# A graph network kernel: first loads issued by a second queue, and a new order of the first steps

**Profile.** The page is one execution under the profiler, slowest core; times in us unless marked ns, Lnnn a source line. Parts: engine busy times, 40 slices in busy tenths (PEclk is TensorE's granted clock), DMA queues, the critical chain, the costliest instruction groups (busy, mean ns, idle before and its releaser), DMA issues.

```text
span 386.0 us, 5005 instructions; the slowest of 8 cores (377.4 to 386.0 us)
## 1 busy us (share of the span) xinstructions
PE 345.2 (89%) x1727; PEld 300.5 (78%) x1727; DVE 275.9 (71%) x513; ACT 169.1 (44%) x277; POOL 162.7 (42%) x135
## 2 busy tenths in 40 slices
PE   4699989979899999999999889789999999999840
PEld 1588778879788888899978678579888888899730
DVE  3468687858739678469869978757869565865697
ACT  2645374465353245344644443544472221353650
POOL 3531646532253350810783686361073362330180
PEclk9699989999899999999999989999999999999995
DMA  6998886576441275775053986859602725040024
GB/s 186 212 161 139 141 216 173 121 168 114 85 88 42 83 168 178 182 141 82 1 79 72 177 163 128 170 141 152 149 0 83 209 82 159 10 155 14 3 82 163
DMA packets 127608, 46.99 MB, mean 122 GB/s; under 512 B 85536, under 2 KB 122912, under 8 KB 127360
## 3 DMA queue, kind: packets, MB, share of 16 engines
q1 hardware_dynamic: 90128, 28.45, 35.1%
q10 hardware_dynamic: 37456, 18.22, 18.8%
HBM read 35.95 MB, written 8.13 MB: 114 GB/s over the span
## 4 chain that ended last, share of the span: by engine, by line
PE 52%; DMA 14%; DVE 10%; ACT 9%; POOL 9%; issue 4%; ACTq 1%; SPq 0%; DVEq 0%; POOLq 0%
PE pm L792 31%; PE pu L916 7%; DMA side<-in_L_gnn_W_left_dram 6%; PE pm L916 6%; POOL rows L703 5%; DMA side<-in_L_gnn_W_right_dram 5%; PE pu L885 3%; POOL wr L734 2%; ACT wr L1023 2%; PE pc L916 2%; DMA ebd<-us 2%; PE pc L940 2%; DVE rows L1191 1%; ACT wl L1013 1%; ACT hl L1072 1%
## 5 line engine op out<-in xcount | busy, mean ns | idle before, releaser
L792 PE MATMUL pm<-ht,wr 128*128 128x512 f32 x828 | 196.2, 394 | 5.3 <-DVE gt L1131 5.2
L792 PEld LDWEIGHTS pm<-ht,wr 128*128 128x128 f32 x828 | 155.9, 190 | 39.3 <-DVE gt L1131 7.0
L703 POOL TENSOR_TENSOR rows<-rows 128x384 f32<-128x384 f32 x44 | 48.2, 1116 | 63.8 <-DVE ht L1131 56.0
L734 POOL TENSOR_TENSOR wr<-side,wr 128x768 fp32r<-128x768 f32 x24 | 48.4, 2017 | 61.5 <-ACT wr L1023 61.2
L1131 DVE TENSOR_TENSOR gt<-pm,gt 128x512 fp32r<-128x512 f32 x48 | 32.5, 686 | 37.2 <-ACT gt L1032 37.0
L1023 ACT CAST wr<-side 128x768 fp32r<-128x768 f32 x40 | 33.2, 834 | 55.6 <-DMA side<-in_L_gnn_W_left_dram 20.6
L1032 ACT CAST gt<-pm 128x512 fp32r<-128x512 f32 x48 | 27.7, 585 | 65.5 <-PE pm L792 51.6
L753 POOL TENSOR_TENSOR hs<-rows,hs 128x768 fp32r<-128x768 f32 x16 | 30.2, 1904 | 15.7 <-ACT hs L991 15.6
L723 POOL TENSOR_TENSOR col<-col,powers 128x1 f32<-128x1 f32 x16 | 11.5, 724 | 45.6 <-DVE col L1328 26.3
L916 PE MATMUL pu<-wl,hs 128*128 128x384 f32 x144 | 28.4, 351 | 2.5 <-ACT side L1059 2.5
L885 PEld LDWEIGHTS pu<-gt,ht 128*128 128x128 f32 x192 | 26.6, 198 | 4.1 <-DVE gt L1131 2.9
(11 more groups left out here) (134 smaller groups left out, 457.8 us busy)
## 6 DMA issues: line engine op xcount, KB each, us to landing
side<-in_L_gnn_W_left_dram ACTq DMA_DIRECT2D x19, 384.0 KB, 4.7
side<-in_L_gnn_W_right_dram ACTq DMA_DIRECT2D x19, 384.0 KB, 5.2
side<-in_x_dram SPq DMA_DIRECT2D x13, 384.0 KB, 4.4
h_dram<-side SPq DMA_DIRECT2D x12, 384.0 KB, 3.7
rows<-h_dram SPq DMA_DIRECT2D x48, 96.0 KB, 4.5
rows<-in_L_gnn_W_lin_dram SPq DMA_DIRECT2D x40, 96.0 KB, 5.2
rows<-in_L_gnn_W_right_dram ACTq DMA_DIRECT2D x4, 384.0 KB, 4.1
out_dram<-side SPq DMA_DIRECT2D x4, 384.0 KB, 2.7
```

Source lines behind the costliest of these rows:

```text
L703: return nc.gpsimd.tensor_tensor(dst, a, b, op).then_inc(made, 1)
L734: nc.gpsimd.tensor_tensor(slot[:, LO], raw_side(n), slot[:, HI].bitcast(F32), ALU.subtract).then_inc(v_split, 1)
L792: last = nc.tensor.matmul(pm[:, k % M_BANKS, t0 * P:t1 * P], wr[:, k % RING, a, kc, :], ht[:, kc, t0:t1, b, :], start=(kc == 0 and n == 0) ...
```

**Old kernel.**

- time, median of 3: 391.08 us (387.97 to 415.85)
- the profiled execution: its time, its span on the slowest core: 387.83 us, 386.0 us
- spans of the 8 cores: 377.4 to 386.0 us
- busy: TensorE, VectorE, ScalarE, GpSimd: 89%, 71%, 44%, 42%
- the chain of work that ended last, by engine: TensorE 52%, DMA 14%, VectorE 10%, ScalarE 9%, GpSimd 9%
- first two of 40 slices: TensorE busy, granted clock, DMA share (tenths): 4 and 6, 9 and 6, 6 and 9

**Reference program.**

```python
h = jnp.maximum(_layernorm(x, axis=-1), 0.0)       # x: (128, 64, 768), float32
for l in range(2):
    m_left  = jnp.einsum('bsh,oh->bso', h, W_left[l])
    m_right = jnp.einsum('bsh,oh->bso', h, W_right[l])
    u_left  = jnp.einsum('bih,bjh->bij', h, m_left) / temper
    u_right = jnp.einsum('bih,bjh->bij', h, m_right) / temper
    u = u_left * adj_tri + u_left * diag_mask + u_right * jnp.swapaxes(adj_tri, 1, 2)
    delta_exp_u = jnp.exp(u) * adj
    attention = delta_exp_u / (jnp.sum(delta_exp_u, axis=2, keepdims=True) + 1e-10)
    h_lin = jnp.einsum('bsh,oh->bso', h, W_lin[l]) + b_lin[l]
    ctx = jnp.matmul(attention, h_lin)
    h = jax.nn.relu(_layer_norm(ctx, ln_a[l], ln_b[l]))
return x + h
```

**Change tried.** ScalarE's queue issues the loads of tile 1 of x and of weight side 0 as its first two instructions; SyncE no longer issues these. SyncE goes from tile 0 to tile 2, tile 3 and side 1. The first row of the first steps has a new order: tile 0's normalisation comes ahead of the cast of side 0 (V.0), tile 1's column work ahead of the split of side 0 (VS.0), VD.3 ahead of V.2, and N.3.1 ahead of VD.4. The warm-up has 8 matmuls ahead of tile 0's transposes, 7 behind them and 1 behind tile 1's, where it had 9, none and 2.

```diff
--- before.py
+++ after.py
@@ -46,7 +46,7 @@
 
 SHARED_TILES = 2
 
-WARM_UP = (9, 2)
+WARM_UP = (8, 7, 1)
 
 LOW_ON_VECTOR = ((3, 5, 7, 11,), (0, 2, 3, 4, 5, 9, 10,), (2, 3, 4, 5,), (3, 5, 7,))
 
@@ -94,8 +94,8 @@
 
 
 FIRST_STEPS = """
-    X.0.1 V.0 N.0.1 VS.0 VD.2 X.1.1 N.1.1 V.1 X.2.1 VS.1 VS.2 P.0 P.1 M.0.0.2 V.2 VD.3 N.2.1 WL.0 X.3.1 M.1.0.2 VD.4
-    N.3.1 X.0.2 X.1.2 P.2 P.3 M.0.2.4 VS.3 V.3 VS.4 M.1.2.4 WL.1 V.4 VD.5 WT.0 VS.6 WBL.0 WA.0 WB.0 SA.0 VD.6 M.2.0.4
+    X.0.1 N.0.1 X.1.1 P.0 N.1.1 V.0 VS.0 P.1 VD.2 M.0.0.2 X.2.1 N.2.1 V.1 VS.1 VD.3 V.2 VS.2 WL.0 X.3.1 M.1.0.2 N.3.1
+    VD.4 X.0.2 X.1.2 P.2 P.3 M.0.2.4 VS.3 V.3 VS.4 M.1.2.4 WL.1 V.4 VD.5 WT.0 VS.6 WBL.0 WA.0 WB.0 SA.0 VD.6 M.2.0.4
     WL.2 VS.5 V.5 WC.0 S.0 VD.7 WCL.0 M.3.0.4 V.6 R.0 VD.8 R.1 V.7 VS.8 VS.9 VD.9 VS.10 SL.0 VS.7 WT.1 M.4.0.4 WB.1
     WBL.1 V.8 M.5.0.4 N.0.2 N.1.2 A WA.1 XL.2.2 SY.0 VD.10 V.9 S.1 M.6.0.4 WC.1 WCL.1 R.2 R.3 XL.3.2 VD.11 M.7.0.4 S.2
     RL.0 V.10 SA.1 M.8.0.4 WT.2 VD.12 X.2.2 X.3.2 SX.0 V.11 WB.2 M.9.0.4 N.2.2 VS.11 VD.13 WBL.2 V.12 N.3.2 RL.1 VS.12
@@ -548,10 +548,10 @@
                 at = slice(half * HALF, (half + 1) * HALF)
                 sp.dma_start(row_slot(0, 0)[:, at], tile_rows(x_rows, 0, 0)[:, at]).then_inc(loaded, 16)
             for t in range(4):
-                if t > 0:
+                if t > 1:
                     load_rows(0, t)
-                if t in (1, 3):
-                    load_side(sp, t // 2)
+                if t == 3:
+                    load_side(sp, 1)
             load_adjacency(0, 0)
 
             def walk(G, steps):
@@ -841,8 +841,8 @@
                                 last = nc.tensor.transpose(p_bank(t, half)[:, j * P:(j + 1) * P],
                                                            row[:, kc * P:(kc + 1) * P], ident)
                             last.then_inc(c_full, 1)
-                        if t == 1:
-                            keep_busy(WARM_UP[1])
+                        if t < 2:
+                            keep_busy(WARM_UP[1 + t])
                     elif kind == "M":
 
 
@@ -948,6 +948,8 @@
 
         @block.scalar
         def _(act):
+            act.dma_start(row_slot(0, 1), x_rows[P:2 * P, :]).then_inc(x_loaded[1], 16)
+            load_side(act, 0)
             act.wait_ge(const_ready, 10)
             for slot in range(3):
                 for part in (HI, LO):
```

**Effect.** New time over old: 1.0137, so slower.

| | before | after |
|---|---|---|
| time, median of 6 runs each | 387.72 us | 393.10 us (391.88 to 394.64) |
| ratio to before, 95% interval | | 1.0137 [1.0084, 1.0190] |
| the profiled execution: its time, its span on the slowest core | 387.83 us, 386.0 us | 393.09 us, 391.4 us |
| busy: TensorE, VectorE, ScalarE, GpSimd | 89%, 71%, 44%, 42% | 88%, 73%, 43%, 42% |
| the chain by engine: TensorE, DMA, VectorE, GpSimd, ScalarE | 52%, 14%, 10%, 9%, 9% | 49%, 11%, 13%, 11%, 10% |

The kernel became slower by 1.4%, 5.4 us. The runs of before that stand beside it have a median of 387.72 us, against the 391.08 us of the first three; the ratio leaves disturbed runs of both kernels out.

A forecast was written before the change was run, and what follows sets the result against it. The prediction took the first 50 us to be bound by rounds of weight loads, not TensorE. Its terms summed to minus 0 to 3 us of 391, likeliest minus 2, giving 389 us, range 384 to 394.

The forecast's parts named there:

- Tile 1's transposes come 2 to 3 us earlier: Start of the kernel: tile 1's transposes were to come 2 to 3 us earlier, but off the chain.
- Side 0 is cast near 10 us and the third side issued near 12.5: Weight loads: side 0 cast after both normalisations, near 10 us; its successor issued near 12.5 us, against 12.26.
- The transfer meets DMA engines that are full either way, and if side 0 lands earlier, 1 to 2 us come off: Third side's load: DMA engines full with or without the change; 1 to 2 us less if side 0 lands earlier.
- Tile 3's column step follows the third side's split, so that side's landing counts: Tile 3's column step still follows the third side's split, 1.84 us from 19.11, so when that side lands counts.
- The fifth side's issue moves 1.5 us back, into slack: Fifth side's issue, at 20.99 us, was to move behind tile 3's normalisation, about 1.5 us later, into slack.
- The first products run at a higher clock: First products on TensorE: at a higher clock and 3 to 5 us earlier, but not on the chain.
- The way to the other side that had been named: Third and fifth sides both start 1 to 2 us later, every later round follows, and the kernel takes 395 us.

**Why the prediction was wrong.**

The forecast was 389 us, 2 us less than the first median of before; measured were 393.1 us, 1.4% more than before. That 393.1 lies between the 384 and 394 that were given is luck: the range was laid around a gain on 391.08, while the median of before in all six runs was 387.72, and the change went the other way.

The main cause is the new order of the first steps. With the order alone, the loads and the warm-up left as before, the kernel took 392.2 us, against 387.4 for the kernel before beside it, ratio 1.0154 [1.0104, 1.0203]. In this kernel the third weight side is late, and GpSimd's column step for tile 3 stands behind the split of that side (the subtraction that makes its low part), as it did before; so tile 3 was normalised 3.0 us later with the order alone and 5.3 us later with the whole change (24.68 and 26.94 against 21.67 us, medians of the cores like all that follow unless it says otherwise), and the first full product was copied out by ScalarE (evacuated) 3.9 and 6.2 us later. From there the shift stays: the first matmul of the first group is 6.2 us later in the changed kernel and the span 5.8 us. With three steps of the order-alone kernel moved, so that tile 3's column step and normalisation come ahead of the third side's split and cast and the fifth side's issue behind tile 3's transposes, it took 388.8 us, against 387.8 beside it, ratio 1.0004 [0.9969, 1.0040], although the third side was as late as before that edit.

In the whole change the path to tile 3 is longer than that, and this the forecast didn't have at all. VectorE takes tile 2's statistics only at 17.06 us instead of 12.74, behind the low parts of tile 1; tile 2's normalisation follows, and now stands ahead of the cast of side 1, which comes at 20.30 instead of 13.79. The fourth side's issue waits for the split of side 1, and the third side's cast stands behind that issue. On six of the eight cores this, and not the third side's load, was the last wait. With the cast put ahead of that issue, it came 1.1 us earlier and the load was the last wait on six cores: the two ends lie close together.

Point by point:

- *Tile 1's transposes come 2 to 3 us earlier.* With the order alone they did, at 11.42 against 13.93 us; in the whole change they came later, at 14.71. There tile 0 lands later: on the slowest cores the second half's statistics started at 7.63 us, held by its load, while before both halves ran back to back from 3.97. And tile 1 now follows tile 0: the low parts of tile 0 stand ahead of tile 1's shift on VectorE; those wait for ScalarE's copies, which wait for tile 0's transposes. The seven warm-up matmuls held tile 1's transposes a little too: with the old warm-up in the changed kernel they began at 14.13.
- *Side 0 is cast near 10 us and the third side issued near 12.5.* This is the step that failed. They came at 13.82 and 16.55 us. The prediction had the cast behind both normalisations, but put nothing down for what tile 1's normalisation now waits for: tile 0's transposes, copies and low parts, all ahead of tile 1's shift. With the order alone tile 1 was normalised at 10.34 and the cast ran 1.9 us late (11.28 against 9.40); in the whole change tile 0 was normalised at 9.04 instead of the 6.18 of the order alone, tile 1 at 12.89, and the cast was 4.4 us late. Side 0's cast had not been late: before, it ran at 9.40 us as soon as the side landed.
- *The transfer meets DMA engines that are full either way, and if side 0 lands earlier, 1 to 2 us come off.* The first half held with the order alone (a DMA share of 0.99 from 15 to 20 us, 0.98 before), but from the issue of the third side to its cast it took 7.20 us instead of 5.96: the later issue was passed on whole, and more. In the changed kernel the share fell to 0.65; the 6.91 us from issue to cast contain the wait for side 1's split, and without that wait it was 5.70. The 1 to 2 us did come off with the second queue alone, where the third side was cast at 16.50 instead of 18.11 us, and the time stayed the same, ratio 1.0009 [0.9979, 1.0039].
- *Tile 3's column step follows the third side's split, so that side's landing counts.* The first half was right, and it carried the loss, as the run with tile 3's steps moved ahead shows. The landing counted with the order alone, on all eight cores; in the whole change it was the last wait on two.
- *The fifth side's issue moves 1.5 us back, into slack.* It moved by 6.1 us (20.89 to 26.94), with tile 3's normalisation ahead of it. Its cast still followed the second evacuation by 0.5 us in both kernels, so it did have slack; only the size was off.
- *The first products run at a higher clock.* They did on the slowest cores: it was full from 10 to 20 us, where it had been 0.68 and 0.64. But TensorE was busy only 2.30 of the 5 us after 20, the clock fell to 0.50 from 25 to 30 us, and there tile 3's transposes and the product behind them are on the chain: from the first of these transposes to the first evacuation 5.3 us (28.62 to 33.94) against 4.2 (22.78 to 26.99). So the lower clock may have cost about 1.1 us of the 6.2, an estimate from these two cores. With the old warm-up in the changed kernel the clock from 25 to 30 us was 0.90 instead of 0.66 and the first evacuation 0.8 us earlier, but the time showed nothing of it (1.0153).

The way to the other side that had been named, the third and fifth sides late by 1 to 2 us and every later round with them, happened in its first half: they were issued 4.4 and 6.1 us late. Late sides alone weren't the price, though: with tile 3's steps moved ahead, in the order-alone kernel, the two were still issued 1.9 and 3.2 us later than before, and at most 0.4% was left of the loss. The new queue and the new warm-up by themselves aren't the cause: the queue alone gave a ratio of 1.0009 [0.9979, 1.0039], and the changed kernel with the old warm-up 1.0153 [1.0111, 1.0194]. In the profiled executions the whole change is 1.4 us longer in span than the order alone (387.95 against 386.60); the timed runs, 1.0137 and 1.0154 with overlapping intervals, don't resolve it. Putting the third side's cast back ahead of the fourth's issue brought nothing that the time shows (1.0153).

What stays open: that the late issue of the third side alone, in the old order, would cost as much. Moving that issue back in the kernel before shifted it by 1.1 us only, and the ratio of 1.0022 [0.9989, 1.0054] can't tell. The run with tile 3's steps moved ahead moved three steps together, and which of them it needs wasn't tried; nor was the same edit in the kernel with the second queue and the new warm-up, where the path is the longer one through tile 2 and side 1.

**What to carry to other kernels.**

A step moved in a common order takes on the waits of all that then stands ahead of it, so before moving steps, write down for each engine what stands ahead of every step on the chain, and what those wait for. Here, with the order alone, tile 1's transposes came 2.5 us earlier, and the cast of side 0, put behind tile 1's normalisation, 1.9 us later; it was the cast that counted. Work that needs no weights (tile 3's column step) shouldn't stand behind a step that waits for a weight load: with that step and the normalisation moved ahead, the third side's lateness of 1.9 us cost at most 0.4%.

**What the runs showed of the hardware that wasn't expected.**

A second queue brought the first bytes earlier, but hardly more of them. As medians of the cores 119 GB/s were moved from 0 to 5 us before, 148 with the second queue alone and 143 in the changed kernel; from 5 to 10 us it was 269, 252 and 253. Over the 10 us that is 193, 199 and 201 GB/s. What changed was who came first, and tile 0, alone at the head of its queue before, came some 3 us later beside tile 1 and side 0 on the slowest cores. There the two rates were 119 and 259 before, 118 and 240 after; the stretches of the kernel before and of the kernel after (the columns as above):

```profile
0.00:5.00 5.00, 1.37 (x4) 0.62 (x5) 1.11 (x4) 1.94 (x7) 2.40 (x17) 1.00 0.55 119
5.00:10.00 5.00, 2.68 (x7) 0.80 (x5) 1.91 (x9) 0.49 (x1) 0.56 (x1) 1.00 0.86 259
```

```profile
0.00:5.00 5.00, 1.35 (x4) 0.60 (x5) 0.09 (x2) 1.94 (x7) 2.42 (x17) 1.00 0.57 118
5.00:10.00 5.00, 2.27 (x6) 0.64 (x4) 2.11 (x8) 0.43 (x1) 0.56 (x1) 1.00 0.90 240
```

The Trainium skill, "DMA: Bandwidth & Descriptors", section "Issuing engines are not separate DMA queues", says that transfers started by different engines run on the same 16 DMA engines and interleave, and that starting them from several saves only the time of issuing. The trace agrees over the first 10 us: 199 GB/s with the second queue alone against 193.

A load's issue didn't wait for the cast that stands ahead of it in ScalarE's order. In the kernel before with the third side's issue moved behind the cast of side 1, its timeline on ScalarE shows the issue 0.51 us ahead of that cast's start:

```profile
12.87 1.03 ACT L1095 ACTIVATE side<-side,col 128x768 f32<-128x768 f32 x1 [1.70 <-DVE col L1401]
13.30 0.44 ACTq L467 DMA_DIRECT2D side<-in_L_gnn_W_left_dram  x1
13.81 0.82 ACT L1023 CAST wr<-side 128x768 fp32r<-128x768 f32 x1
```

That is why the dose of that run was so small: 1.1 us where 2.4 had been expected.

A gain at the start doesn't always reach the end, though the loss here did. With the queue alone the first product was evacuated 1.3 us earlier (25.66 against 27.00 us, medians of the cores); at the first matmul of the first group 0.8 us of it was left (78.22 against 79.00), and the time was unchanged within its interval of about 1.2 us to either side.
